# Cross-attention and routed feed-forward, 16 batches on one core: x for the queries loaded turned and scaled from batch 6 on

### What does this kernel compute?

```python
def layernorm(x):                     # over the last axis, eps 1e-5
    return (x - x.mean(-1)) / sqrt(x.var(-1) + eps)

# x: (16, 256, 128), ctx: (16, 64, 128), 16 heads of 8, all float32
q = layernorm(x) @ Wq.T + bq
k = ctx @ Wk.T + bk;  v = ctx @ Wv.T + bv
attn = softmax(q k^T / sqrt(8)) v     # head by head
x = x + attn @ Wo.T + bo
z = layernorm(x)
e = argmax(z.mean(tokens) @ Wr + br)  # one of 8 experts for each batch
x = x + relu(z @ W1[e] + b1[e]) @ W2[e] + b2[e]
```

### Which lines change?

From batch 6 on, x is loaded a second time, turned, as `x_t`. VectorE turns the reciprocal deviations of two batches into rows (`scale_rows`), SyncE stores the rows to DRAM (`store_scale`) and, at the start of the next step, loads them again spread over all 128 partitions (`spread_scale`). GpSimd multiplies the turned x by them (`scale_x`). The mean is taken out by a matrix applied to Wq once at the start (`centre`, `wq_c`). TensorE's turn of x, its copy and the scaling on ScalarE stay for batches 0 to 5 alone; the deviations are worked out for two batches at a time.

```diff
         QB = 3
+        OLD = 6
         cst = sb("cst", [P, CONST_W])
...
         ve1 = sb("ve1", [P, B, QT, 1])
-        nm1 = sb("nm1", [P, B, QT, 1])
-        shift1 = sb("shift1", [P, B, QT, 1])
+        nm1 = sb("nm1", [P, OLD, QT, 1])
+        shift1 = sb("shift1", [P, OLD, QT, 1])
         stats2 = sb("stats2", [P, 2, QT, 6])
         mv2 = sb("mv2", [P, 2, QT, 2])
         rstd2 = sb("rstd2", [P, 2, QT, 1])
         ve2 = sb("ve2", [P, 2, QT, 1])
-        xn1 = sb("xn1", [P, B, QT, D])
+        xn1 = sb("xn1", [P, OLD, QT, D])
+        xt_sb = sb("xt_sb", [P, B - OLD, TOK])
+        rstd_rows = sb("rstd_rows", [2 * B, 2, P])
+        scale_bc = sb("scale_bc", [P, B - OLD, TOK])
+        wq_c = sb("wq_c", [P, P])
         xn1_t = sb("xn1_t", [P, TOK])
...
         XLOADS = [0, 1, 2, 4, 10, B]
+        XTLOADS = [OLD, 10, B]
+        ROWS_AT = {3: (6, 8), 5: (8, 10), 7: (10, 12), 9: (12, 14), 11: (14, 16)}
+        XS_AT = {t: t + 2 for t in range(OLD - 2, B - 2)}
         PIECE = 4
         CLOADS = [0, 4, 8, B]
         STATS_AT = {-3: (0,), -2: (1,), 0: (2, 3), 1: (4, 5), 2: (6, 7), **{t: (t + 5,) for t in range(3, B - 5)}}
         SCALE_AT = {-3: ((0, 1),), -2: ((1, 2),), 0: ((2, 3),), 1: ((3, 4),), 2: ((4, 6),), 3: ((6, 8),),
-                    **{t: ((t + 4, t + 5),) for t in range(4, B - 4)}}
-        XN_AT = {1: (3,), 2: (4,), 3: (5,), 4: (6, 7), **{t: (t + 3,) for t in range(5, B - 3)}}
+                    **{t: ((t + 3, t + 5),) for t in range(5, B - 4, 2)}}
+        XN_AT = {1: (3,), 2: (4,), 3: (5,)}
         LATE = 1
...
 
+        scratch = nc.dram_tensor("scratch", (B, TOK), F32, kind="Internal").ap()
         block = ctx.enter_context(nc.Block())
...
                 sp.dma_start(x_sb[:, a:b], x[a:b].rearrange("b (p q) d -> p b q d", q=QT)).then_inc(x_in[k], 16)
+
+            def load_xt(k):
+                a, b = XTLOADS[k], XTLOADS[k + 1]
+                sp.dma_start(xt_sb[:, a - OLD:b - OLD], x_t[a:b].rearrange("b p t -> p b t")).then_inc(xt_in[k], 16)
+
+            def store_scale(k, a, b):
+                sp.wait_ge(rows_done, k + 1)
+                sp.dma_start(scratch[a:b].rearrange("b (q t) -> (b q) t", q=QT), rstd_rows[2 * a:2 * b, k % 2, :]
+                             ).then_inc(rows_out, 16)
+
+            def spread_scale(k, a, b):
+                sp.wait_ge(rows_out, 16 * (k + 1))
+                sp.dma_start(scale_bc[:, a - OLD:b - OLD].rearrange("p b t -> p (b t)"),
+                             scratch[a:b].rearrange("b t -> (b t)").unsqueeze(0).to_broadcast([P, (b - a) * TOK])
+                             ).then_inc(scale_in[k % 2], 16)
 
...
             for t in STEPS:
+                if t - 1 in ROWS_AT:
+                    spread_scale((t - 4) // 2, *ROWS_AT[t - 1])
                 if live(t - 6):
...
                     load_x(3)
+                if t == 1:
+                    load_xt(0)
                 if t == 2:
                     load_x(4)
+                if t == 4:
+                    load_xt(1)
+                if t in ROWS_AT:
+                    store_scale((t - 3) // 2, *ROWS_AT[t])
                 if t == 0:
...
             nc.gpsimd.memset(minus_one[:], -1.0).then_inc(half_set, 1)
+            nc.gpsimd.memset(rstd1[:], 0.0).then_inc(rstd_set, 1)
             nc.gpsimd.memset(k_stack[:, :, 4 * KEYS:], 0.0).then_inc(kzero_pool, 1)
...
                 pool.wait_ge(ve1_done, b)
+                if a == 0:
+                    pool.wait_ge(rstd_set, 1)
                 nc.gpsimd.tensor_tensor(rstd1[:, group], ve1[:, group], like(minus_half), ALU.pow
                                         ).then_inc(rstd1_done, b - a)
-                if a >= ON_DVE:
+                if ON_DVE <= a < OLD:
                     nc.gpsimd.tensor_tensor(nm1[:, group], mv1[:, group, :, 0:1], like(minus_one), ALU.mult
...
                                       ).then_inc(vfill_done, 1)
+
+            def scale_x(n):
+                k = (n - OLD) // 2
+                pool.wait_ge(scale_in[k % 2], 16 * (k // 2 + 1))
+                pool.wait_ge(xt_in[0 if n < XTLOADS[1] else 1], 16)
+                nc.gpsimd.tensor_tensor(xt_sb[:, n - OLD], xt_sb[:, n - OLD], scale_bc[:, n - OLD], ALU.mult
+                                        ).then_inc(xs_done, 1)
 
...
                     add_bo(t - 2)
+                if t in XS_AT:
+                    scale_x(XS_AT[t])
                 if live(t - 3):
...
                     normalise_x(n)
-                if live(t + 2) and t >= RAMP - 1:
-                    xn1_transposed(t + 2)
                 if t in (5, 6):
...
                 if g == 2:
-                    pe.wait_ge(bo_done, 1)
+                    pe.wait_ge(wqc_done, 1)
                 nc.tensor.matmul(k_bank(g), const("wk_t"), ctx_sb[:, KGROUPS[g][0]:KGROUPS[g][1]],
...
                 pe.wait_ge(cst_in[1], 16)
-                nc.tensor.matmul(bank_f[:, 0, 0:P], const("bv_rep"), const("wo_t"), start=True, stop=True
+                nc.tensor.matmul(bank_f[:, 0, 0:P], const("bv_rep"), const("wo_t"), start=True, stop=True)
+                nc.tensor.matmul(bank_f[:, 1, 0:P], const("centre"), const("wq_t"), start=True, stop=True
                                  ).then_inc(bv_proj, 1)
...
                     pe.wait_ge(klo_done, 3)
-                pe.wait_ge(xn1t_done, min(n + 3, B))
+                pe.wait_ge(xn1t_done, min(n + 2, OLD))
                 for shalf in range(2):
...
             def project_q(n):
-                pe.wait_ge(xn1t_done, n + 1)
+                if n < OLD:
+                    pe.wait_ge(xn1t_done, n + 1)
+                else:
+                    pe.wait_ge(xs_done, n + 1 - OLD)
+                    pe.wait_ge(wqc_done, 1)
                 if n >= 1:
...
                     pe.wait_ge(route_done, n - 4)
-                nc.tensor.matmul(bank_q[:, 1, :], const("wq_t"), xn1_t[:], start=True, stop=True
-                                 ).then_inc(q_proj, 1)
+                weights, tokens = (const("wq_t"), xn1_t[:]) if n < OLD else (wq_c[:], xt_sb[:, n - OLD])
+                nc.tensor.matmul(bank_q[:, 1, :], weights, tokens, start=True, stop=True).then_inc(q_proj, 1)
 
...
                     up(t - 5, 1)
-                if live(t + 2) and t >= RAMP - 1:
-                    transpose1(t + 2)
                 if live(t - 5):
...
                 nc.vector.tensor_tensor(bo_all[:], bank_f[:, 0, 0:P], const("bo_row"), ALU.add).then_inc(bo_done, 1)
+                nc.vector.tensor_copy(wq_c[:], bank_f[:, 1, 0:P]).then_inc(wqc_done, 1)
 
...
                 st.then_inc(st1_done, 1)
+
+            def scale_rows(k, a, b):
+                dve.wait_ge(rstd1_done, b)
+                if k >= 2:
+                    dve.wait_ge(rows_out, 16 * (k - 1))
+                for g in range(P // 32):
+                    rows = slice(32 * g, 32 * (g + 1))
+                    tr = nc.vector.transpose(rstd_rows[:, k % 2, rows], rstd1[rows].rearrange("p b q o -> p (b q o)"))
+                tr.then_inc(rows_done, 1)
 
...
                     stats1_of(n)
+                if t in ROWS_AT:
+                    scale_rows((t - 3) // 2, *ROWS_AT[t])
                 if t == -1:
...
     parts["bo_row"][:] = a["L0_xattn_bo"][None]
+    parts["centre"][:] = np.eye(P, dtype=f32) - f32(1.0 / D)
     parts["wr"][:] = a["L0_ffn_Wr"]
...
     ], axis=2)
-    arrays = {"x": x, "ctx_t": ctx.transpose(0, 2, 1), "consts": consts, "experts": experts}
+    arrays = {"x": x, "x_t": x.reshape(B, P, TOK // P, D).transpose(0, 3, 2, 1).reshape(B, D, TOK), "ctx_t": ctx.transpose(0, 2, 1), "consts": consts, "experts": experts}
 
...
```

More of the change, by code:

```diff
@@ L21 @@
            ("half_mask", 2), ("max_rows", 2), ("v_fill", 32), ("wv_t", P), ("wo_t", P),
-           ("bv_rep", P), ("bo_row", P), ("br_row", 8)]
+           ("bv_rep", P), ("bo_row", P), ("br_row", 8), ("centre", P)]
 COL = {}
@@ L29, with xattn_moe_kernel @@
 FIRST_W = COL["wv_t"][0]
-def xattn_moe_kernel(nc, x, ctx_t, consts, experts, out):
+def xattn_moe_kernel(nc, x, x_t, ctx_t, consts, experts, out):
     B, TOK, D = x.shape
@@ L153, in xattn_moe_kernel @@
         x_in = [sem(f"x_in{k}") for k in range(len(XLOADS) - 1)]
+        xt_in = [sem(f"xt_in{k}") for k in range(len(XTLOADS) - 1)]
+        rows_out = sem("rows_out")
+        scale_in = [sem(f"scale_in{k}") for k in range(2)]
+        rows_done = sem("rows_done")
+        wqc_done = sem("wqc_done")
+        xs_done = sem("xs_done")
+        rstd_set = sem("rstd_set")
         cst_in = [sem(f"cst_in{k}") for k in range(2)]
@@ L1037, in _ @@
                     invert_sums(t - 2)
-_ARGS = ["x", "ctx_t", "consts", "experts"]
+_ARGS = ["x", "x_t", "ctx_t", "consts", "experts"]
 def kernel(**inputs):
```

### What did one profiled run look like?

One profiled execution on the slowest core, in us unless ns is written; L12 is line 12 of the kernel. 1 busy time (PEld: TensorE's weight loads), 2 busy tenths in 40 slices (PEclk: granted clock), 3 DMA queues, 4 the chain that ended last, 5 costly groups with the idle time before them and its releaser, 6 DMA issues.

```text
span 168.9 us, 4124 instructions
## 1 busy us (share of the span) xinstructions
PE 148.9 (88%) x1226; PEld 112.8 (67%) x1226; DVE 120.9 (72%) x334; ACT 110.7 (66%) x278; POOL 108.4 (64%) x186
## 2 busy tenths in 40 slices
PE   7879189797649999999999999999998999779793
PEld 5546055454527878788787878787876777558583
DVE  4579753889596898989898987979797926453211
ACT  3224766868667879889896969787593846243440
POOL 7265777077565799898987777473835585595210
PEclk9999857999995999999999999999999999999999
DMA  5837426374324645564727465564636444355141
GB/s 162 202 124 245 162 66 252 131 236 146 123 53 163 177 152 194 172 194 139 239 97 257 134 211 191 177 205 159 208 128 204 138 167 124 144 169 171 45 162 33
DMA packets 24582, 27.27 MB, mean 161 GB/s; under 512 B 4464, under 2 KB 19952, under 8 KB 24560
## 3 DMA queue, kind: packets, MB, share of 16 engines
q1 hardware_dynamic: 22704, 26.13, 47.0%
q10 hardware_dynamic: 1856, 0.88, 2.0%
HBM read 12.58 MB, written 2.10 MB: 87 GB/s over the span
## 4 chain that ended last, share of the span: by engine, by line
PE 67%; ACT 9%; POOL 7%; DVE 6%; issue 6%; DMA 2%; SPq 0%; ACTq 0%; POOLq 0%; DVEq 0%
PE bank_g L804 15%; PE bank_g L692 10%; PE bank_c L776 6%; PE bank_g L742 6%; PE bank_d L776 5%; PE bank_q L755 5%; PE bank_e L729 4%; POOL xn L402 4%; PE bank_a L729 3%; PE bank_a L673 3%; PE bank_f L820 3%; DMA ctx_sb<-in_ctx_t 2%; ACT probs_t L522 2%; POOL rstd L396 2%; ACT hid_t L562 2%
## 5 line engine op out<-in xcount | busy, mean ns | idle before, releaser
L804 PE MATMUL bank_g<-ew,hid_t 128*128 128x128 f32 x256 | 32.5, 280 | 1.4 <-ACT hid_t L562 1.2
L804 PEld LDWEIGHTS bank_g<-ew,hid_t 128*128 128x128 f32 x256 | 30.3, 191 | 4.1 <-issue 4.0
L995 DVE RECIPROCAL inv_sum<-denom 128x256 f32<-128x256 f32 x16 | 27.7, 1732 | 0.1
L402 POOL TENSOR_SCALAR xn<-x,mv,rstd 128x128 f32<-128x128 f32 x32 | 25.3, 799 | 1.7
L916 DVE TENSOR_TENSOR y_sb<-bank_g,x_b 128x256 f32<-128x256 f32 x16 | 6.8, 425 | 18.7 <-PE bank_g L804 17.9
L439 POOL TENSOR_TENSOR x_b<-x,ew 128x256 f32<-128x256 f32 x16 | 11.7, 730 | 11.1 <-DMA ew<-in_experts 10.5
L562 ACT ACTIVATE hid_t<-bank_c,ew 128x256 f32<-128x256 f32 x32 | 13.5, 475 | 8.1 <-PE bank_c L776 8.1
L530 ACT COPY heads_sb<-bank_g 128x512 f32<-128x512 f32 x16 | 9.4, 586 | 14.0 <-PE bank_g L692 14.0
L393 POOL TENSOR_TENSOR ve<-mv,eps_sb 128x2 f32<-128x2 f32 x16 | 3.1, 197 | 24.0 <-DVE mv L965 24.0
L692 PE MATMUL bank_g<-probs_t,v_all 128*32 128x256 f32 x256 | 17.7, 395 | 0.7 <-ACT v_all L500 0.3
L776 PE MATMUL bank_c<-xn_t,ew 128*128 128x256 f32 x64 | 16.6, 382 | 0.0
(11 more groups left out here) (96 smaller groups left out, 398.4 us busy)
## 6 DMA issues: line engine op xcount, KB each, us to landing
q_stack<-q_parts SPq DMA_DIRECT2D x48, 128.0 KB, 2.3
ew<-in_experts SPq DMA_DIRECT2D x16, 320.0 KB, 3.0
ew<-in_experts SPq DMA_DIRECT2D x16, 258.0 KB, 2.7
denom<-heads_sb SPq DMA_DIRECT2D x16, 128.0 KB, 2.1
numer<-heads_sb SPq DMA_DIRECT2D x16, 128.0 KB, 2.1
out_y<-y_sb SPq DMA_DIRECT2D x16, 128.0 KB, 2.0
x_sb<-in_x SPq DMA_DIRECT2D x2, 768.0 KB, 4.9
k_stack<-k_parts SPq DMA_DIRECT2D x6, 128.0 KB, 2.1
```

Of the source, the lines that this page charges most:

```text
L402: nc.gpsimd.tensor_scalar(xn2[:, par, q, :], x1[:, n % 3, q, :], mv2[:, par, q, 0:1], rstd2[:, par, q, :], ALU.subtract, ALU.mult).then_in ...
L804: mm = nc.tensor.matmul(bank_g[:, 0, q * P:(q + 1) * P], hid_t[:, c, q * P:(q + 1) * P], w2_of(par, c), start=(c == 0 and q == 0), stop=(c ...
L995: nc.vector.reciprocal(inv_sum[:], denom[:, n % 2]).then_inc(inv_done, 1)
```

### How long did it take before?

| | |
|---|---|
| time, median of 3 (lowest to highest) | 168.96 us (168.59 to 170.85) |
| the profiled execution's own span | 168.9 us |
| TensorE busy | 148.9 us, 88% |
| VectorE / ScalarE / GpSimd busy | 120.9 / 110.7 / 108.4 us |
| DMA engines, first queue | 47.0% of 16 engines' span |
| chain that ended last | TensorE 67%, ScalarE 9%, GpSimd 7%, VectorE 6% |
| L402, second normalising, GpSimd | 32 times, 799 ns each |
| L439, adding a 128x256 tile, GpSimd | 16 times, 730 ns each |
| L506, first normalising, ScalarE | 28 times, 486 ns each |

### What was predicted before the run?

The prediction took TensorE to bound the steady steps, 7.74 us each, with a second chain through GpSimd's second normalising ending at the same moment. It summed 169.0 + 7.5 - 1.1 + 0.5 = 175.9 us, range 171.0 to 180.0.

### Did it help?

New time over old: 1.0628, so slower.

The changed kernel takes 180.69 us (median of four, 179.28 to 181.68), the kernel before 169.89 us beside it: 1.0628 times as long, 95% interval 1.0542 to 1.0714, or some 10.7 us. It is slower, as forecast, but the time lies just over the range of 171.0 to 180.0 us. The profiled execution has a span of 179.8 us. Ratios are to the kernel before, timed anew beside each set of runs, and leave out executions over 1.5% above the fastest of their kernel; medians keep them.

What follows compares the result with a forecast made beforehand.

Steps and rivals of the forecast that it cites:

- The second normalising waits behind the scaling in every second step: GpSimd, steps 4, 6, 8, 10 and 12: scaling waits for spread deviations; each step grows about 1.5 us, 7.5 us together.
- Every step without that wait gives 0.22 us back, as TensorE's list bounds it: TensorE, the other five of ten steps: the removed turns of x give back 0.22 us each, 1.1 us.
- SyncE's wait for the store costs mostly beside that delay: SyncE, same five steps: its wait holds back the sums for the reciprocal, mostly beside the delay; no separate size.
- Half a microsecond for two more loads in the ramp: Ramp: two more loads of x add 0.5 us.

### Why the kernel became slower, and where the prediction went wrong

The main cause is one wait in front of a full chain. Every second step GpSimd had to scale the turned x before the second normalising, and the factors for it had only left for DRAM at the end of the step before. Stored, waited for and spread, they landed some 5 us later: in step 10 the store was issued at 97.84, the spread at 99.43, and the scaling began at 102.82 after 3.35 us of idle time on GpSimd. TensorE then stood for the second normalising. Steps 6, 8, 10 and 12 together grew by 8.4 us. With the scaling alone moved behind the second normalising the kernel took 174.1 us instead of 180.7 us.

Point by point:

- *The second normalising waits behind the scaling in every second step.* Right in mechanism, and mis-sized: forecast 1.5 us in each of five steps, measured 2.1 us (8.36 / 4) in each of four. In step 10 it came out as forecast (1.57 us). In steps 6, 8 and 12 the store was issued 1.5 to 1.6 us behind the second turn before it, where 1.1 us had been read from the kernel before. The way from the store's issue to the scaling took 4.9 to 5.4 us in the four steps, where 4.7 had been taken: the spread 3.3 to 3.5 us instead of the 2.7 of an expert load of the same size, the store of four short rows 1.6 to 1.8 us instead of 2.0. In step 4, still in the ramp, GpSimd's wait of 1.55 us was followed by another for VectorE and cost nothing (6.75 us, before 6.74). That the whole term came out only 0.9 us over its 7.5 is partly luck, as the one step too many stood against the four that were put too short.
- *Every step without that wait gives 0.22 us back, as TensorE's list bounds it.* Wrong, and this is a step of the sum that failed. With the turn alone taken out, the kernel before took 169.64 us beside 169.58 us. The chain of waits named TensorE piece by piece, but the turn had filled a time in which TensorE would have waited for ScalarE's relu, and the second normalising on GpSimd ends in the same moment. The trace of the kernel before had it already: its step from 120.82 to 128.57 has no turn of x in it any more and takes 7.75 us, like the others.
- *TensorE's clock in the steps behind the waits.* Not in the prediction, which put it at nothing. This is the largest term that it lacked. TensorE's idle time at the end of steps 6 and 8 was followed by a granted clock of 0.50, 1.2 GHz, at the start of the next step: steps 7 and 9 took 9.07 and 9.03 us where 7.7 us had been usual. Steps 11 and 13 followed such waits too and kept the full clock. With zeros multiplied through the waits, steps 7 and 9 took 7.90 and 7.78 us at full clock and the kernel 178.64 us, inside the range of 171.0 to 180.0, so this term is about 2 us. The Trainium skill, in "TensorE: Matmul & The Clock Gate", Part 1, says that the throttled state is the default and that activity releases it. With the clock at 1.00 where zeros filled the wait and at 0.50 in the same place where nothing did, the trace agrees for these two waits.
- *SyncE's wait for the store costs mostly beside that delay.* In the changed kernel nothing speaks against it, but no run there tried it alone. With the scaling moved, VectorE still waited 3.9 us for denominators in four steps. With the spread put behind the numerators as well, those waits were gone and the kernel took 172.65 us instead of 174.1 us, though the intervals of the two ratios (1.0054 to 1.0233, 1.0159 to 1.0345) overlap, so a second cost of its own is likely and not shown. The wait itself can't be dropped: the Trainium skill, in "DMA: Bandwidth & Descriptors", section "Two DMAs through the same engine are not ordered", has the issuing engine wait for the first transfer's semaphore before it issues one that reads what the first wrote. No run here tried it without.
- *Half a microsecond for two more loads in the ramp.* Not seen. The first second turn came at 42.52 us instead of 43.50, but with the ramp as it was and only the later turns gone it came at 41.85, so the difference is within what single executions vary by. Step 5 varies too: 8.6 us in most profiled executions, 9.8 to 9.9 in two, the changed kernel's among them. From 50 to 55 us the changed kernel's clock was at 0.50 throughout, that of the kernel before at 0.70 and then 0.62, so this looks like the clock again.

In the two profiled executions the terms add up: ramp -1.0, step 5 +1.2, the four waits +8.4, steps 7, 9 and 11 together +2.7, the end -0.3, in all 10.9 us before rounding. The forecast of 6.9 us lacked the clock, counted 1.1 us of a gain that does not exist, and had the waits 0.9 us too short in all.

What stays open is the last 2.7 us between the kernel before and the one with the scaling behind the second normalising and the spread behind the numerators. VectorE's turns of the deviations are at most a part of it: without them the kernel took 172.18 us instead of 172.65 us.

### What carries over to other kernels?

A value that goes through DRAM and back costs two transfers and a wait between them, here about 5 us, so the step that uses it must lie at least that far behind the step that makes it, and the user should stand in the list behind whatever the critical chain needs from the same engine. Before a gain is taken from a chain that names one engine throughout, look for a step in the same trace that already lacks the work: if it is no shorter, something else ends at the same time. A wait on TensorE can cost more than its length, as the clock may be low behind it; multiplying zeros through it shows how much, here about 2 us for two of four waits.

### What did the runs show of the hardware?

The spread of two batches' rows of 256 deviations over 128 partitions, 256 KB written, had a median of 3.3 to 3.6 us in the five kernels that make it, against 2.6 to 2.8 us for expert loads of 258 KB. In the changed kernel the store of four rows of 128 numbers landed 1.57 us after its issue in step 9 and 1.80 us in step 11. Waits of TensorE for GpSimd at the ends of steps 6, 8, 10 and 12 were followed by half clock in two of the four cases only: behind 2.06 and 1.65 us, and not behind 1.46 and 2.46 us.
